# Routing search: fourteen rounds from a register loop, written out with constant waits and columns

**Trace summary.** One profiled execution on the slowest core, in us unless ns is written; L12 is line 12 of the kernel. 1 busy time (PEld: TensorE's weight loads), 2 busy tenths in 40 slices (PEclk: granted clock), 3 DMA queues, 4 the chain that ended last, 5 costly groups with the idle time before them and its releaser, 6 DMA issues. The chain is left out here.

```text
span 4095.3 us, 71251 instructions
## 1 busy us (share of the span) xinstructions
PE 3407.3 (83%) x23668; PEld 2579.5 (63%) x23669; DVE 2376.1 (58%) x4753; ACT 2003.0 (49%) x4064; POOL 1205.8 (29%) x1029
## 2 busy tenths in 40 slices
PE   4499958989898559994399889999999999739982
PEld 4499945555554459994299756666566566528972
DVE  4644445656564464444855566765765775586565
ACT  1566634445444166664444355655655655444430
POOL 2144331112110224433265130221121120026656
PEclk9999988999899579997599989999999999959996
DMA  3234220000000234325155420110010010224564
GB/s 127 94 85 102 47 70 6 17 17 17 23 21 17 84 105 107 86 35 140 57 166 164 154 69 1 32 32 16 18 32 25 9 32 6 78 92 159 169 178 139
DMA packets 204794, 289.67 MB, mean 71 GB/s; under 512 B 32864, under 2 KB 165984, under 8 KB 204256
## 3 DMA queue, kind: packets, MB, share of 16 engines
q1 hardware_dynamic: 151520, 172.13, 12.8%
q0 software_dynamic: 52992, 113.82, 11.9%
HBM read 193.20 MB, written 92.67 MB: 70 GB/s over the span
## 5 line engine op out<-in xcount | busy, mean ns | idle before, releaser
L2567 ACT ACTIVATE e_prob<-e_s_ps,e_small 128x512 f32<-128x512 f32 x512 | 346.8, 684 | 170.6 <-PE e_t_ps L2457 91.6
L2704 DVE TENSOR_REDUCE e_small<-e_s_ps 128x2 f32<-128x1024 f32 x256 | 313.1, 1223 | 146.3 <-PE e_s_ps L2444 140.2
L1929 ACT ACTIVATE b_pt<-b_t_ps 128x1024 f32<-128x1024 f32 (+3 forms) x256 | 180.8, 706 | 317.4 <-PE b_t_ps L1857 317.1
L2658 POOL TENSOR_TENSOR e_wide<-e_small,const 128x512 f32<-128x512 f32 x64 | 66.6, 1041 | 775.7 <-DVE e_small L2812 775.7
L2457 PE MATMUL e_t_ps<-const,e_prob 128*128 128x128 f32 x2048 | 270.7, 274 | 8.6 <-ACT e_pt L2556 6.2
L2478 PE MATMUL e_z_ps<-e_pt,e_v 128*64 128x512 f32 x1024 | 275.5, 617 | 0.4 <-DVE e_zf L2819 0.4
L2457 PEld LDWEIGHTS e_t_ps<-const,e_prob 128*128 128x128 f32 x2048 | 234.4, 141 | 56.6 <-issue 21.1
L2134 DVE TENSOR_REDUCE b_small<-b_s_ps 128x2 f32<-128x1024 f32 (+3 forms) x256 | 209.6, 819 | 90.8 <-PE b_s_ps L1836 87.3
L2710 DVE COPY e_pt<-e_t_ps 128x512 f32<-128x512 f32 x256 | 175.3, 685 | 61.1 <-PE e_t_ps L2457 56.3
L706 DVE TENSOR_TENSOR ae_h_lo<-ae_hid,ae_h_hi 128x512 fp32r<-128x512 f32 x128 | 88.7, 693 | 206.4 <-ACT ae_h_hi L653 206.4
L706 DVE TENSOR_TENSOR ce_h_lo<-ce_hid,ce_h_hi 128x512 fp32r<-128x512 f32 x128 | 88.6, 692 | 205.5 <-ACT ce_h_hi L653 205.5
(11 more groups left out here) (787 smaller groups left out, 11284.0 us busy)
## 6 DMA issues: line engine op xcount, KB each, us to landing
o_rows_dram<-d_big SPq DMA_DIRECT2D x36, 512.0 KB, 2.6
o_rows_dram<-f_big SPq DMA_DIRECT2D x36, 512.0 KB, 2.6
ae_raw<-w_dram SPq DMA_DIRECT2D x16, 1024.0 KB, 9.7
ce_raw<-w_dram SPq DMA_DIRECT2D x16, 1024.0 KB, 9.2
d_big<-x_dram SPq DMA_DIRECT2D x16, 512.0 KB, 6.6
f_big<-x_dram SPq DMA_DIRECT2D x16, 512.0 KB, 6.5
d_raw<-m_dram SPq DMA_DIRECT2D x54, 128.0 KB, 3.4
f_raw<-m_dram SPq DMA_DIRECT2D x54, 128.0 KB, 3.3
```

The source lines that it names most:

```text
L1929: act.activation(pt[:, kt % 2, a, :, 0:width], t_ps[:, :, 0:width], ACT.Exp).then_inc(p_ready, 1)
L2567: act.activation(prob[:, at], s_ps[:, at], ACT.Exp, bias=nmx[:, at:at + 1], accum_out=sums[:, buf, h * QT + s:h * QT + s + 1]).then_inc(p_ ...
L2704: dve.tensor_reduce(nmx[:, at:at + 2], s_ps[:, at:at + 2], AX.X, ALU.max, negate=True).then_inc(mx_ready, 1)
```

**Old kernel.**

| what | value |
|---|---|
| median of 3 runs | 4102.97 us (4098.13 to 4109.86) |
| the profiled execution's own time | 4097.13 us |
| its span, first to last instruction | 4095.3 us |
| PE busy | 3407.3 us (83%) |
| DVE busy | 2376.1 us (58%) |
| ACT busy | 2003.0 us (49%) |
| POOL busy | 1205.8 us (29%) |
| mean granted TensorE clock | 0.913 |

**Reference program.**

```python
def _L0_ffn_ref(x, Wg, W1, b1, W2, b2):
    n = b * l                                  # 4096 tokens
    k = min(max(int(n * C / e), 1), n)         # 1024 per expert, 8 experts
    S = jax.nn.sigmoid(xt @ Wg).T
    G, I = jax.lax.top_k(S, k)
    ex = xt[I]
    hid = jax.nn.gelu(jnp.einsum('ekh,ehf->ekf', ex, W1) + b1[:, None, :], approximate=False)
    out = (jnp.einsum('ekf,efh->ekh', hid, W2) + b2[:, None, :]) * G[..., None]
    new_x = jnp.zeros_like(xt).at[I.reshape(-1)].add(out.reshape(-1, h))
...
x = x + 0.5 * _L0_ffn_ref(_layernorm(x), ...)
x = x + _L0_attn_ref(_layernorm(x), ...)
x = x + 0.5 * _L0_ffn_ref(_layernorm(x), ...)
x = x + 0.5 * _L1_ffn_ref(_layernorm(x), ...)
x = x + _L1_attn_ref(_layernorm(x), ...)
x = x + 0.5 * _L1_ffn_ref(_layernorm(x), ...)
```

**Patch.** The loop instruction is replaced, on DVE and on PE, by a Python loop, so that the fourteen rounds stand in the program one behind the other. The wait values and the columns of `units` become constants, and the two calls of `st.enter`, which set the register sum for `Steps`, go. All instructions on data stay, in the same order. `ffn0_route` is called twice, so both searches change. Lines behind the loop move up by three, so that 390, 393, 394, 395 and 398 before are 388, 391, 392, 393 and 395 in the changed file.

```diff
-            with pe.Fori(0, ROUNDS) as i:
+            for i in range(ROUNDS):
                 pe.wait_ge(cnt_ready, i + 1)
                 pe.matmul(sm[:, 0:WAYS], same_expert, count[:], start=True, stop=True).then_inc(tot_ready, 1)
...
-            base = st.n
-
-            with dve.Fori(0, ROUNDS) as i:
-                st.enter(i * 3 + base)
+
+            for i in range(ROUNDS):
                 for n, passed in enumerate((ge, over, tie)):
                     last = dve.tensor_scalar(passed[:], lk[:], cand[:, n:n + 1], None, ALU.is_ge, ALU.add, accum_out=count[:, n:n + 1])
                 last.then_inc(cnt_ready, 1)
                 dve.wait_ge(tot_ready, i + 1)
                 st.link(dve.tensor_scalar(got[:], sm[:, 0:WAYS], CAP - 0.5, None, ALU.is_ge, ALU.add, accum_out=many[:]))
-                st.link(dve.scalar_tensor_tensor(lo[:], many[:], units[:, ds(i, 1)], lo[:], ALU.mult, ALU.add))
-                st.link(dve.scalar_tensor_tensor(cand[:], ways, units[:, ds(i + 1, 1)], lo[:].to_broadcast([P, WAYS]),
+                st.link(dve.scalar_tensor_tensor(lo[:], many[:], units[:, i:i + 1], lo[:], ALU.mult, ALU.add))
+                st.link(dve.scalar_tensor_tensor(cand[:], ways, units[:, i + 1:i + 2], lo[:].to_broadcast([P, WAYS]),
                                                  ALU.mult, ALU.add))
-            st.enter(ROUNDS * 3 + base)
             st.link(dve.tensor_scalar(high[:], lo[:], units[:, ROUNDS - 1:ROUNDS], None, ALU.add))
```

**Estimate beforehand.** The prediction took DVE's chain through PE and back to bound the searches; replacing holes of 9.9 and 9.8 us by 1.7 us of links each gains 16.3 us, so 4102.97 - 16.3 = 4086.7 us, range 4078 to 4097.

**After the run.** Change in run time: -0.61%.

The changed kernel takes 4078.78 us (median of 6 runs, 4068.06 to 4080.59), against 4103.22 (6 runs, 4093.37 to 4109.86) for the kernel before beside it: ratio 0.9939, 95% interval [0.9929, 0.9949], so 24.4 us faster by the medians (21 to 29 by the interval). The time lies in the forecast range, 0.8 us above its low end of 4078 and 7.9 us under the forecast; the gain is one and a half times the 16.3 us of the sum. The profile after is of the fastest of the six executions, 4068.06 us, 10.7 under their median, and that before is of one 6 us under its median, so the profiles differ by more, 29.0 us of span, than the medians do.

A forecast was written before the change was run, and what follows sets the result against it.

The forecast's parts named there:

- low end: Range's lower limit, 4078 us: links that cost nothing, 4083.3, less the 4.8 us by which the lowest run lies under its median.
- the sum: Both searches: 8.2 + 8.1 = 16.3 us gained, so 4102.97 - 16.3 = 4086.7 us; given 76%.
- The bound: In both searches the DVE-PE-DVE chain sets the length, no engine is full; what the search gives back, experts start earlier.
- Register waits, the return, 43 links at 0.04: DVE in each search: 43 constant-wait links at 0.04 us, 1.7 us, replace holes of 9.9 and 9.8 us; gain 16.3.
- The rival that only the return goes: DVE's 0.15 us holes in the searches stay, only the loop's return is saved: 7.1 us, 4095.9 us; chance 12%.
- PE's loop goes, "I cost it at nothing": PE in the searches: no gain, since PE stands idle 2.76 us before each matmul, shrinking by 0.6 and never gone.
- Code: DVE's 140 written-out instructions a search: fetching taken as nothing, at most 5.2 us for both searches.
- the rival of code moved across borders: DVE's tile loops of `moe` may fetch at each of 32 returns: up to 4169.9 us; chance 5%.
- Nothing arrives at the end: Rival: the searches shorten but a later phase takes it back, 4103 us; chance 7%.
- the sign of being right: Gathers after the searches: first gather of "a" at about 148 us, that of "c" earlier by some 16.

The follow-up runs named there:

- half: Kernel before with DVE's search loop run seven times with two rounds in its body, waits and columns still registers: one run, 4093.63 us against 4100.03.
- pe_out: Kernel before with only PE's fourteen matmuls written out in both routings, DVE keeping its register loop: ratio 0.9981 to before.
- dve_out: Kernel before with only DVE's rounds written out in both routings, PE keeping its register loop: ratio 0.9956 to before.
- pad119: Kernel before, both loops kept, with 119 or 120 already met waits on DVE in each routing, hidden while it awaits PE's logits: ratio 1.0017 to before.
- pe_pad48: Kernel before, both loops kept, with 48 already met waits on PE at the start of the first routing, where it is idle: ratio 1.0031 to before.

**Why the prediction was right, and where it was not.**

- *The bound*: right for the search. What DVE's chain gave back in the first search, 8.3 us, the first gather has (8.6).
- *Register waits, the return, 43 links at 0.04*: right in size, 16.5 us against 16.3, and a round of 2.69 us. The rival that only the return goes fell: every hole of 0.15 went to 0.04. The reason was half right: the dear thing is the instruction of its own that waits and sums, and a register wait on the operation costs 0.04 too (half). Where the prediction weighed the Trainium skill's page "VectorE: DVE Perf Modes", section "The DRAIN you can't avoid" (a semaphore between dependent operations costs nothing extra), this narrows the disagreement: for waits on the operation a link of 0.04 leaves little to disagree about, though no run here has such a link without a semaphore; for the form with an instruction ahead, 0.15, the trace does not agree.
- *PE's loop goes, "I cost it at nothing"*: this term was wrong. Inside the search it holds: PE's idle time before a matmul shrinks from 2.76 to 2.10 us and covers everything. But pe_out alone measured 7.8 us (4 to 11). The step looked at the search and not at PE's code further on, whose new position is what the runs speak for; where the time is saved stays open.
- *Code, and the rival of code moved across borders*: looked at DVE, whose returns cost 56 ns and whose part of the change brought no surplus (dve_out). The 172 blocks that it read do not follow DVE's code: dve_out, with DVE's rounds written out, has 172 too, and pe_out 165. The kind of effect was real, on PE, with either sign; on DVE a shift by idle waits cost 3.2 us in a search (pad119). The prediction said that no row here shows a loop that pays at each return. Two do, lines 1701 and 2543 on PE, with up to 4.1 us. The Trainium skill's page "Runtime: NRT & Kernel Launch", section "Instruction fetch mechanics", has a taken branch out of the stored code stall for a fetch: these rows agree, with one block of q8 in each return. The same section calls the crossing of a block border mostly hidden; pe_pad48 agrees for most of its 170 blocks, and if the five stalls are such crossings, these cost 12.2 us.
- *Nothing arrives at the end*: fell; the end moved by more than the searches, and the gather of "c" by 22.0 us where some 16 was named as the sign of being right.
- *The numbers*: that the time lies in the range, by 0.8 us, is luck. The range held it because its low end was the lowest run's distance from the median, not because a gain of 24 us had been worked out.

**What to carry to other kernels.**

A chain of short dependent operations in a register loop pays for the form of its waits: look in the program for waits and sums that stand as instructions of their own, and price them from a written-out stretch of the same engine. When a change adds or takes away instructions on an engine with long code, ask for that engine's loop returns, its waits on nothing and the blocks of the instruction queue in the whole program, and don't credit a change of a few tenths of a per cent to its idea before the same shift has been tried with idle instructions.

**What the hardware showed that was not expected.**

- Returns of PE's loops in the attention layers take 3.3 to 4.1 us in the kernel before, each with one block of 16 KB on the instruction queue; DVE's, ACT's and POOL's take 40 to 74 ns.
- Eleven to sixty-four idle instructions on PE, hidden where they stand, move stalls of 1.5 to 3 us between lines of layers that run hundreds of microseconds later. Where one of them stands, a block of instructions is on its way.
- Sixty idle instructions on DVE, hidden where they stand, make a search loop behind them 3.2 us longer.
- A wait against a register costs a link of 0.04 us on the operation, and 0.15 on an instruction of its own that also sums registers.
